# Reordering the start of a fused Mamba-2 and feed-forward kernel, dividing its tiles anew over the steps, and sharing the change of batch row between two engines

**Profile.** How to read it: one execution, slowest core, us unless ns; L and a number is a source line. 1 busy time by engine, 2 the same in 40 slices (tenths; PEclk the granted TensorE clock), 3 DMA queues, 4 the chain that set the end, 5 groups by cost and what they waited for, 6 DMA issues and landing times. The chain is left out here.

```text
span 1787.5 us, 27028 instructions
## 1 busy us (share of the span) xinstructions
PE 1736.0 (97%) x10204; PEld 1396.3 (78%) x10204; DVE 1371.6 (77%) x1648; ACT 1134.2 (63%) x1490; POOL 891.3 (50%) x643
## 2 busy tenths in 40 slices
PE   8889999999999999999999999999999999899998
PEld 7668888887878788777888787878887888677587
DVE  4688887888888888788888888888888888664173
ACT  4766757676676677675767667666767675652040
POOL 3345555455555655455645555565545555444050
PEclk9999999999999999999999999999999999999999
DMA  5653535353534534444635354453434353533040
GB/s 164 184 151 105 177 107 175 101 163 97 160 113 118 169 116 148 130 146 130 199 107 163 100 158 113 121 166 116 148 113 148 105 179 106 160 99 115 6 115 24
DMA packets 167345, 233.00 MB, mean 130 GB/s; under 512 B 26320, under 2 KB 98640, under 8 KB 167216
## 3 DMA queue, kind: packets, MB, share of 16 engines
q1 hardware_dynamic: 167216, 231.28, 42.8%
HBM read 224.94 MB, written 6.29 MB: 129 GB/s over the span
## 5 line engine op out<-in xcount | busy, mean ns | idle before, releaser
L1160 PE MATMUL ring<-hid,w 128*128 128x512 f32 (+1 forms) x3984 | 964.3, 396 | 10.4 <-DVE hid L1067 2.9
L1160 PEld LDWEIGHTS ring<-hid,w 128*128 128x128 f32 (+1 forms) x3984 | 738.6, 188 | 182.9 <-issue 27.9
L532 POOL TENSOR_TENSOR w<-w_room,w 128x512 fp32r<-128x512 f32 (+1 forms) x332 | 427.2, 1294 | 459.0 <-ACT w L639 457.6
L826 DVE SCALAR_TENSOR_TENSOR cacc<-ring,cpar,cacc 128x511 f32<-128x511 f32 (+2 forms) x480 | 358.8, 748 | 221.5 <-ACT cacc L649 209.1
L649 ACT ACTIVATE cacc<-ring,cpar 128x512 f32<-128x512 f32 x160 | 123.8, 774 | 216.7 <-PE ring L1160 213.1
L639 ACT ACTIVATE w<-w_room 128x512 fp32r<-128x512 f32 (+1 forms) x332 | 204.6, 619 | 18.1 <-DMA w_room<-ffn_up 10.6
L717 ACT ACTIVATE E<-E 128x1024 f32<-128x1024 f32 x128 | 135.1, 1056 | 101.5 <-DVE E L909 100.9
L657 ACT ACTIVATE xc<-cacc 128x512 f32<-128x512 f32 x160 | 100.9, 631 | 117.3 <-DVE cacc L826 117.2
L909 DVE TENSOR_TENSOR E<-E,pM 128x1024 f32<-128x1024 f32 x128 | 155.2, 1213 | 5.3 <-DMA E<-cs_rows 3.6
L568 POOL TENSOR_TENSOR yhl<-y,yhl 128x1024 fp32r<-128x1024 f32 x64 | 153.7, 2401 | 0.0
L917 DVE TENSOR_TENSOR E<-E,pM 128x1024 f32<-128x1024 f32 x128 | 149.9, 1212 | 0.0
(11 more groups left out here) (125 smaller groups left out, 2118.2 us busy)
## 6 DMA issues: line engine op xcount, KB each, us to landing
w_room<-w_pieces SPq DMA_DIRECT2D x288, 256.0 KB, 3.0
E<-cs_rows SPq DMA_DIRECT2D x128, 512.0 KB, 4.8
wo_room<-w_out SPq DMA_DIRECT2D x64, 512.0 KB, 5.5
ecsb<-ecs_rows SPq DMA_DIRECT2D x96, 256.0 KB, 4.4
w_room<-ffn_gate SPq DMA_DIRECT2D x20, 256.0 KB, 3.5
w_room<-ffn_up SPq DMA_DIRECT2D x20, 256.0 KB, 3.2
acc<-hid_rows SPq DMA_DIRECT2D x8, 256.0 KB, 4.1
stat_rows<-wo_room SPq DMA_DIRECT2D x1, 2048.0 KB, 8.1
```

The source lines that it names most:

```text
L532: pool.tensor_tensor(w[:, k, 1, :, 0:r], w_room[:, k, 1, :, 0:r], w[:, k, 0, :, 0:r].bitcast(F32), ALU.subtract).then_inc(w_lo, 1)
L826: dve.scalar_tensor_tensor(out=o, in0=bank(job)[:, 0:S - d], scalar=cpar[:, u % 2, t, TAPS - 1 - d:TAPS - d], in1=o, op0=ALU.mult, op1=ALU ...
L1160: mm = pe.matmul(bank(job)[0:r, :], w[:, wslot(job), x, k, 0:r], hid[:, v, k, :], start=(i == 0), stop=(i == len(passes) - 1))
```

**Timings so far.**

| | before |
|---|---|
| time, median of 3 runs | 1787.95 us (1787.53 to 1790.15) |
| the profiled execution | 1789.35 us, span 1787.5 us |
| TensorE matmul busy | 1736.0 us, 97% |
| TensorE weight load | 1396.3 us, 78% |
| VectorE | 1371.6 us, 77% |
| ScalarE | 1134.2 us, 63% |
| GpSimd | 891.3 us, 50% |
| DMA | 233.00 MB, mean 130 GB/s |

**Computes.**

```python
# x: [2, 512, 512]; 128 heads of 64, 8 groups, state 128, chunks of 128 tokens, all float32
def _L0_attn_ref(hidden, in_proj_w, conv_w, conv_b, dt_bias, D, norm_w, out_proj_w):
    gate, xBC, dt = split(hidden @ in_proj_w.T)            # 8192, 8192 + 2*8*128, 128 columns
    xBC = silu(causal_conv_of_4_taps(xBC) + conv_b)        # by channel, along the tokens
    x, Bm, Cm = split(xBC)
    dt = clip(softplus(dt + dt_bias), 0.001, 100)
    cs = cumsum(dt * A) within each chunk                  # A = -(1..128), by head
    Lmat = where(lower triangle, exp(cs_l - cs_s), 0)
    Ydiag = (Cm Bm^T * Lmat) (x * dt)
    states = Bm^T (exp(cs_last - cs) * x * dt)             # carried from chunk to chunk,
    Yoff = Cm prev * exp(cs)                               # times exp(cs_last) each time
    y = (Ydiag + Yoff + x * D) * silu(gate)
    return (y / rms of each group of 1024 channels * norm_w) @ out_proj_w.T

x = layernorm(x + _L0_attn_ref(x, ...))
x = layernorm(x + (silu(x @ W_gate.T) * (x @ W_up.T)) @ W_down.T)    # 1376 hidden columns
```

**Patch.** Before the first step, unit 0's gate and convolution tiles alternate, the division of the steps' jobs is new, and the two tiles of unit 1 come last. VectorE's softplus chain for dt runs among the taps of these tiles. `ecsT` moves from E into `ecsb`, E's loads for steps 0 and 1 are issued right after the cs rows are stored, and unit 0 takes its cs columns and its gst from SBUF. In step 0 the scores and the state come earlier on VectorE. In each unit's second step there are four gate tiles and no convolution tile; the fourth has four convolution tiles and one gate tile. Unit 15's gate tiles 6 and 7 are made in that unit's own first step. At the change of row (`TURN`) ScalarE copies the new activations before its exponentials, and the low halves are made by VectorE (two) and GpSimd (two). `square_sum` is issued after the first eight matmuls of `project_out`, not before them.

```diff
-        ecsT = E[:, 0, HALF:HG, :]
+        ecsT = ecsb[:, :, :]
...
-        before = [("g", 0, t) for t in range(XT)] + [("c", 0, t) for t in range(CT)]
-        before.insert(XT + 2, ("g", 1, 0))
-        before.insert(XT + 7, ("g", 1, 1))
-        FIRST_E = XT + 8
+        before = [("g", 0, 0), ("g", 0, 1), ("g", 0, 2), ("c", 0, 0), ("g", 0, 3), ("c", 0, 1), ("g", 0, 4),
+                  ("c", 0, 2), ("g", 0, 5), ("c", 0, 3), ("g", 0, 6), ("c", 0, 4), ("g", 0, 7)]
+        before += [("c", 0, t) for t in range(5, CT)] + [("g", 1, 0), ("g", 1, 1)]
+        SUMS = 11
+        TURN = CPB * (G - 1) - 1
...
             if u + 1 < U:
-                c = [[0, 1, 2], [3], [4, 5, 6], [7, 8, 9]][q]
-                g = [[0, 1], [2, 3, 4], [5, 6], [7]][q]
+                kinds = [[("c", 0), ("c", 1), ("g", 0), ("c", 2), ("g", 1)],
+                         [("g", 2), ("g", 3), ("g", 4), ("g", 5)],
+                         [("c", 3), ("g", 6), ("c", 4), ("c", 5)],
+                         [("c", 6), ("c", 7), ("c", 8), ("c", 9), ("g", 7)]][q]
+                if u == 0:
+                    kinds = [[("c", 0), ("g", 2), ("c", 1)],
+                             [("g", 3), ("g", 4), ("g", 5), ("g", 6)],
+                             [("c", 2), ("c", 3), ("c", 4), ("c", 5)], kinds][min(q, 3)]
                 if n == 0:
-                    return [[("c", 1, 0)], [], [("c", 1, 1)], [], [("c", 1, 2)]]
+                    return [[("c", 1, 0)], [], [("g", 1, 2)], [], [("c", 1, 1)]]
+                if u == U - 2:
+                    kinds = [k for k in kinds if k not in (("g", 6), ("g", 7))]
                 parts = [[(k, u + 1, t)] for k, t in kinds]
+                if n == TURN:
+                    return parts[:3] + [parts[3] + parts[4], []]
...
-            return {0: [[], [], [], [("x", c) for c in range(CPB)], f[0]],
+            return {0: [[("g", u, 6)], [("g", u, 7)], [], [("x", c) for c in range(CPB)], f[0]],
...
 # GpSimd
+            def turn_rest(k):
+                pool.wait_ge(hid_hi, 2 + k + 1)
+                pool.tensor_tensor(hid[:, 1, k, :], hid_room[:, 1, k, :], hid[:, 0, k, :].bitcast(F32),
+                                   ALU.subtract).then_inc(turn_lo, 1)
...
 # VectorE, before the first step: evacuate(before[...]) stands between the operations of the dt chain
+            evacuate(before[:4])
...
-            group_sums(0)
+            dve.tensor_copy(cs_ps.rearrange("p (c h) -> p c h", c=CPB), by_group(csf)[:, 0, 0:CPB, :]
+                            ).then_inc(cs_done, 1)
+            evacuate(before[SUMS + 1:SUMS + 3])
+            dve.wait_ge(pre_act, 7)
+            dve.tensor_copy(gst[:, 0, :, :, :], stat[:, 0, 0:S_CS, 0:CPB, :])
...
 # VectorE, in a step
+                if n == 0:
+                    scores(n)
...
+                if n == 0:
+                    state(n)
...
-                if q < CPB - 1:
+                if q == 1:
+                    exponents(n + 1, 1)
+                    scale_wo(u, 0, 2)
+                if 0 < n and q < CPB - 1:
                     state(n)
-                if n + 1 < NS:
+                if q == 1:
+                    scale_wo(u, 2, XT)
+                elif n + 1 < NS:
                     exponents(n + 1, 1)
-                if q == 1:
-                    scale_wo(u, 0, XT)
...
 # TensorE
             def project_out(n):
...
                 for t in range(XT):
                     pe.matmul(bank(job)[:, :], yhl[:, 0, t, :], wo[:, 0, t, :], start=(t == 0), stop=False)
+                square_sum(n)
                 pe.wait_ge(y_lo, n + 1)
```

More of the change, by code:

```diff
@@ L140, in build @@
         hid_lo = sem("hid_lo")
+        turn_lo = sem("turn_lo")
         cs_stored = sem("cs_stored")
@@ L259, in jobs_of @@
             if u + 1 < U:
-                c = [[0, 1, 2], [3], [4, 5, 6], [7, 8, 9]][q]
-                g = [[0, 1], [2, 3, 4], [5, 6], [7]][q]
-                if n == 0:
-                    return [[("c", 1, 0)], [], [("c", 1, 1)], [], [("c", 1, 2)]]
-                if q == 1:
[L265 to L269, removed]
+                kinds = [[("c", 0), ("c", 1), ("g", 0), ("c", 2), ("g", 1)],
[6 more added lines that the diff above has]
+                             [("c", 2), ("c", 3), ("c", 4), ("c", 5)], kinds][min(q, 3)]
+                if n == 0:
+                    return [[("c", 1, 0)], [], [("g", 1, 2)], [], [("c", 1, 1)]]
+                if u == U - 2:
+                    kinds = [k for k in kinds if k not in (("g", 6), ("g", 7))]
                 parts = [[(k, u + 1, t)] for k, t in kinds]
+                if n == TURN:
+                    return parts[:3] + [parts[3] + parts[4], []]
                 return parts + [[]] * (5 - len(parts))
             f = [[("f", i, x) for x in range(2)] for i in range(FT)]
-            return {0: [[], [], [], [("x", c) for c in range(CPB)], f[0]],
+            return {0: [[("g", u, 6)], [("g", u, 7)], [], [("x", c) for c in range(CPB)], f[0]],
                     1: [f[1], f[2], [], f[3], []],
@@ L276, in jobs_of @@
                     3: [f[7], f[8], [], [], []]}[q]
-        TURN = CPB * (G - 1) - 1
         def late(n):
@@ L423, in _ @@
             load_cpar(1)
-            for job in before[:XT]:
+            for job in before[:SUMS + 1]:
                 load_after(job)
-            for q in range(CPB):
-                sp.dma_start(acc[:, q, :], hid_rows[:, q, :]).then_inc(acc_in, 16)
-            load_after(before[XT])
             sp.wait_ge(pre_act, 4)
@@ L432, in _ @@
                              ).then_inc(cs_stored, 16)
-            load_after(before[XT + 1])
+            load_after(before[SUMS + 1])
+            sp.wait_ge(cs_stored, 16 * G)
+            load_e(0)
+            for job in before[SUMS + 2:SUMS + 4]:
+                load_after(job)
             sp.wait_ge(pre_act, 7)
-            sp.dma_start(stat_rows.rearrange("g p n -> p g n"),
-                         stat[:, :, :, :, :].rearrange("p g q c h -> p g (q c h)")).then_inc(stat_stored, 16)
-            load_after(before[XT + 2])
+            load_e(1)
+            for job in before[SUMS + 4:SUMS + 6]:
+                load_after(job)
             for g in range(G):
@@ L440, in _ @@
                              ).then_inc(ecs_stored, 16)
[L441 to L445, removed]
+            for job in before[SUMS + 6:SUMS + 8]:
+                load_after(job)
+            sp.dma_start(stat_rows.rearrange("g p n -> p g n"),
+                         stat[:, :, :, :, :].rearrange("p g q c h -> p g (q c h)")).then_inc(stat_stored, 16)
+            for job in before[SUMS + 8:]:
+                load_after(job)
+            for q in range(CPB):
+                sp.dma_start(acc[:, q, :], hid_rows[:, q, :]).then_inc(acc_in, 16)
+            load_wo(0)
             sp.wait_ge(ecs_stored, 16 * G)
[L447 to L450, removed]
             def store_acc(q):
@@ L463, in _ @@
                 j = jobs_of(n)
-                if n + 1 < NS:
+                if 0 < n and n + 1 < NS:
                     load_e(n + 1)
@@ L494, in _ @@
                     sp.wait_ge(conv_mm, cno(G - 1, CT - 1))
+                    sp.wait_ge(gate_mm, gno(G - 1, XT - 1))
                     for k in range(KT):
@@ L611, in _ @@
                     split_after(job)
+                if n == TURN:
+                    for k in range(KT // 2, KT):
+                        turn_rest(k)
                 if n > CPB * (U - 1) + 1:
@@ L697, in evacuate @@
                         pending.append(job)
-                    if job in piece and piece[job] + 3 >= NW:
+                    if job in piece and piece[job] + 3 >= NW and job != before[SUMS + 1]:
                         split_hi(piece[job] + 3)
@@ L742, in _ @@
             act.activation(ln_ez1, ez1, ACT.Ln).then_inc(pre_act, 1)
-            evacuate(before[:XT])
-            evacuate(before[XT:XT + 1])
+            evacuate(before[:SUMS + 1])
+            split_hi(piece[before[SUMS + 1]] + 3)
             act.wait_ge(pre_pe, 4)
@@ L750, in _ @@
             act.activation(stat[:, :, S_CD], stat[:, :, S_CD], ACT.Exp).then_inc(pre_act, 1)
-            evacuate(before[XT + 1:FIRST_E])
+            evacuate(before[SUMS + 1:-2])
+            flush()
+            evacuate(before[-2:])
             for h in range(2):
@@ L754, in _ @@
             decays(0)
-            evacuate(before[FIRST_E:])
-            flush()
             for n in range(NS):
@@ L773, in _ @@
                 evacuate(j[2])
+                if n == TURN:
+                    evacuate(j[3])
                 if n + 1 < NS:
@@ L777, in _ @@
                     rectified(n + 1, 1)
+                    if n == TURN:
+                        for k in range(KT):
+                            act.wait_ge(turn_in[k], 16)
+                            act.activation(hid[:, 0, k, :], hid_room[:, 1, k, :], ACT.Copy).then_inc(hid_hi, 1)
                     decays(n + 1)
-                evacuate(j[3])
+                if n != TURN:
```

(68 more changed lines are left out.)

**After the run.** The edit saved 1.0% of the run time.

The changed kernel takes 1771.67 us, median of 5 runs (1769.87 to 1774.55), against 1789.86 us of the kernel before in runs beside it (1787.53 to 1790.67): a ratio of 0.9898, with a 95% interval of 0.9887 to 0.9909. The profiled execution took 1772.95 us with a span of 1771.0 us.

What follows compares the result with a forecast made beforehand. The prediction took TensorE to bound the kernel and summed its idle time and slow matmuls: start 10, steady units 12, row change 2, last unit 3, together 27 us. 1788 less 27 gives 1761 us, range 1750 to 1774.

Steps and rivals of the forecast that it cites:

- The start: Before the first L1336 scores: about 14.5 us lost on TensorE; E ready before its reader, some stalls stay, 10 us gained.
- Steady units: Each unit's second step: L1336 waits about 1 us for scores, 14.8 us in all; convolution tile leaves, 12 us gained.
- this wait is the gain: Second step of each unit: taking 2.32 us of VectorE out removes the roughly 1 us score wait, counted as 12 us.
- The square sum: Moving it behind eight matmuls costs nothing while VectorE is not ahead.
- strongest way to slower: Fourth step's four convolution tiles make L1336 wait 1.5 us in 15 units, start gain fails: 1800 us; slower 0.03.
- Row change: 2.9 us wait shrinks, as ScalarE copies before its exponentials and GpSimd takes half: 2 us gained.
- Last unit: First step: two gate tiles fill idle time, perhaps 6 us; the steps they leave run short on TensorE: net 3 us.

**Why the prediction was right, and where it was too high.**

The forecast was 1761 us, 27 us less than before, in a range of 1750 to 1774; 1771.7 was measured. The direction and the mechanism were right: no matmul went, and TensorE's idle time shrank from 51.5 to 33.1 us. The main cause of the outcome is that TensorE waits less in four separate places, which shortened the start by 4.4 us, the twelve steady units (a unit is four steps) by 4.3, the unit with the row change by 4.1 and the last two units by 4.9. The two largest terms of the forecast came out at less than half, and that the total still fell inside the range is in part luck: the row change gave twice its term, and the end gained 2.3 us that no term had.

**The start, forecast 10 us, measured 4.4.** The forecast said that E, the decayed scores, would be ready before its reader. It was: of TensorE's idle time between 50 us and step 0's score matmuls, 13.2 us in seven waits, one wait of 4.1 us is left, and these matmuls start at 94.48 instead of 103.76 us, 9.3 us earlier. What failed is to count that as gained. Steps 0 and 1 wait 4.1 and 3.1 us for VectorE, which waits in order for the first tap of a convolution tile that ScalarE runs behind 5.3 us of exponentials and their table load, and the four groups of matmuls behind these waits take about 5 us more than at full clock. With these taps ahead of the exponentials the two waits went to 0 and 0.5 us, but the kernel still took 1770.8 us: ScalarE reached the square of y at 106.7 us in both, VectorE waited 5.1 us for it, and by step 3 nothing of it was left. So what the early start runs into is the exchange between ScalarE's and VectorE's in-order queues through the first two steps (ScalarE idles 4.5 us in it too); the forecast looked at when TensorE's and VectorE's inputs were ready, and never at ScalarE's queue. That costs 3.1 us of the 9.3; another 1.8 us goes in steps 2 and 3, where unit 0 now has four convolution tiles in its third step and the square sum waits 1.2 us for VectorE in its fourth. Whether a shorter ScalarE queue would give some of it back was not tried. Nor did a run put the start back, in whole or in part, so how the 4.4 us divide over the order of the tiles, the early loads of E and the copies inside SBUF is not shown.

**Steady units, forecast 12 us over 15 units, measured 4.3 over twelve.** The forecast took the wait of about 1 us in each unit's second step as the gain, 0.8 us a unit; measured were 0.36. That wait was indeed due to the convolution tile there: with the old division put back alone, a unit takes 95.9 us again and the kernel 1776.7. But the step "this wait is the gain" failed twice. First, the wait went to 0.25 us, not to 0: two slices of the output weights' scaling now run ahead of the state addition, beside GpSimd's weight split, and take 3.2 us instead of 1.35. With all eight slices behind the addition VectorE is 25 us less busy in all, this wait is gone and the kernel takes 1766.4 us. The forecast did not look at this move at all. Second, the fourth step got 2.3 us more VectorE work, and the third and fourth step together lose 0.34 us around the square sum, for which VectorE is now only just in time (0.05 us). So 0.73 us won in the second step less 0.37 us lost in the others leaves 0.36 us a unit.

**The square sum, forecast to cost nothing.** This matmul, which sums the squares of y, moved behind the first eight matmuls of the output projection. That cost nothing, but the forecast missed what it is for. With it alone put back ahead of the projection the kernel takes 1822.6 us, 51 us more than the changed kernel and 34 us more than before the change: TensorE waits 39.7 us for VectorE's reduction in 30 places, where it now waits 1.9 us in two. The new division pays only with that move. The forecast's strongest way to slower, four convolution tiles in the fourth step that make the score matmuls wait, named the right step and tiles but the wrong reader: the square sum would have waited. At the very end the move also takes 2.3 us off the last two steps (52.2 us before and with the square sum put back, 49.9 after), which no term of the sum had.

**Row change, forecast 2 us, measured 4.1.** The forecast had the wait of 2.9 us for the new activations shrink by 2. It went altogether, and the slow matmuls behind it too (12 of them took 4.18 us before, 3.02 after), which the forecast left out. With only the old order of copies and VectorE alone on the subtraction put back, this unit takes 2.4 us more and the kernel 1776.0 us; the other 1.6 us belongs to the other parts of the change.

**Last unit, forecast 3 us net, measured 2.6 up to the scores of the last unit's first step.** The size is right, for half the reason and so in part by luck: with the two gate tiles alone put back into the unit before, this stretch is 1.4 us longer, not 3, and the kernel's 1773.0 us can't be told from the changed one. The two steps that the tiles leave are full on VectorE, as forecast: 5.7 us of matmuls left and the steps became 3.8 us shorter.

**What to carry to other kernels.**

Work that becomes ready earlier is worth only what the next busy in-order queue allows: before counting a gain at the start, follow the queues of the other engines through the steps behind it, each in its order. When work moves from one step to another, list every reader in the receiving step and its slack, not only the one that waited before; here the small matmul of the square sum was that reader, and letting eight matmuls go ahead of it decided between 1% faster and 2% slower. A filler put into an engine's idle gap can cost more than the gap, if it meets another engine at the same memory: here two slices took 1.9 us more, for a gap of 1.3 us.

**What the runs showed of the hardware that was not expected.**

VectorE and GpSimd slowed each other where both read two tiles of SBUF. At 496 us in the changed kernel, single instructions read: GpSimd's split 1.27 us (496.40), VectorE's slice 1.51 us (496.71), GpSimd's next 1.75 us (497.64), VectorE's next 1.79 us (498.14); alone they take 1.29 (GpSimd) and 0.74 (VectorE). The ends come one after another, as if each had waited for the other's instruction to end. By the Trainium skill, "SBUF — State Buffer", section "Who interferes with whom", a VectorE instruction with two SBUF inputs contends with a GpSimd instruction that reads SBUF, and the ports that they share are an exclusive lock. The trace agrees: the convolution taps, of the same operation with one input in PSUM, stay between 0.74 and 0.75 us in all 480, and with the slices moved behind the addition they take 0.75 us and GpSimd's splits 1.28 and 1.30. The DMA, busy at a share of 0.81 beside the slow slices, is not the cause: at 1555.88 us in the changed kernel a slice took 0.74 us at a share of 0.99, with GpSimd idle.

The clock's loss is not tied to the idle time alone: after nearly the same idle gaps in the last unit's first step (0.5, 0.7, 1.9 and 0.5 to 0.8 us), the granted clock stayed at 1.00 over the stretch in the changed kernel, and 24 matmuls took 5.75 us. With the weight slices in one piece it was 0.95 (1500 to 1532 us) and they took 6.68 us, with the row change put back 0.90 (1508 to 1542 us) and 8.35 us. So 1 to 3 us between two single profiles can be the clock's.
